# The last 256 rows of a hybrid block on 8 cores: one unit of 256 rows made into two of 128

**Trace summary.** How to read it: one execution, slowest core, us unless ns; L and a number is a source line. 1 busy time by engine, 2 the same in 40 slices (tenths; PEclk the granted TensorE clock), 3 DMA queues, 4 the chain that set the end, 5 groups by cost and what they waited for, 6 DMA issues and landing times. The chain is left out here.

```text
span 255.4 us, 5096 instructions; the slowest of 8 cores (251.3 to 255.4 us)
## 1 busy us (share of the span) xinstructions
PE 224.9 (88%) x1648; PEld 155.4 (61%) x1648; DVE 189.4 (74%) x592; ACT 158.6 (62%) x323; POOL 100.3 (39%) x124
## 2 busy tenths in 40 slices
PE   0687996899998999979999999999999998978956
PEld 0434543557555676747577658785786775757745
DVE  5327875799899999998899994468996888342560
ACT  2056895889757777636576564880877567742542
POOL 3177987496525230224599400400203023511220
PEclk9999997999999999999999999999999999999999
DMA  6661256748753695688530000000000000000001
GB/s 168 179 131 17 53 80 126 116 77 124 108 70 59 81 130 86 109 198 111 71 53 1 3 0 6 0 4 0 1 3 1 3 2 3 0 1 3 0 0 44
DMA packets 7978, 14.18 MB, mean 56 GB/s; under 512 B 1130, under 2 KB 2026, under 8 KB 7946
## 3 DMA queue, kind: packets, MB, share of 16 engines
q1 hardware_dynamic: 7104, 12.26, 28.6%
q10 hardware_dynamic: 576, 1.03, 1.4%
q0 software_dynamic: 272, 0.56, 1.3%
HBM read 4.02 MB, written 0.26 MB: 17 GB/s over the span
## 5 line engine op out<-in xcount | busy, mean ns | idle before, releaser
L821 ACT ACTIVATE probs<-shared 128x512 f32<-128x512 f32 (+1 forms) x160 | 78.1, 566 | 37.9 <-PE shared L584 23.1
L1002 DVE CUSTOM_DVE_ANT_0 shared<-shared,future_strip 128x128 f32<-128x128 f32 (+3 forms) x128 | 60.9, 503 | 7.4 <-PE shared L562 7.0
L562 PE MATMUL shared<-k,q 121*128 121x512 f32 (+2 forms) x192 | 58.7, 391 | 3.2 <-issue 2.2
L584 PE MATMUL shared<-q,k 123*128 123x256 f32 x320 | 55.1, 295 | 3.0 <-DMA q<-m_parts 2.0
L584 PEld LDWEIGHTS shared<-q,k 123*128 123x128 f32 x320 | 46.4, 189 | 10.6 <-DMA q<-m_parts 5.6
L1005 DVE TENSOR_REDUCE mx<-shared 128x1 f32<-128x512 f32 x64 | 43.8, 685 | 6.5 <-PE shared L562 6.2
L1224 POOL TENSOR_SCALAR_AFFINE_SELECT probs<-probs 128x256 f32<-128x256 f32 x48 | 20.4, 442 | 60.3 <-ACT probs L821 59.3
L562 PEld LDWEIGHTS shared<-k,q 121*128 121x128 f32 x192 | 32.4, 191 | 16.0 <-issue 8.6
L611 PE MATMUL shared<-probs,v_all 128*32 128x256 f32 (+1 forms) x640 | 38.4, 363 | 1.0 <-POOL probs L1224 1.0
L611 PEld LDWEIGHTS shared<-probs,v_all 128*32 128x32 f32 x640 | 17.1, 109 | 15.7 <-issue 3.5
L1162 POOL TENSOR_TENSOR rstd<-var_eps,half_neg 128x2 f32<-128x2 f32 (+1 forms) x10 | 8.3, 835 | 43.8 <-DVE var_eps L930 43.8
(11 more groups left out here) (152 smaller groups left out, 339.7 us busy)
## 6 DMA issues: line engine op xcount, KB each, us to landing
q<-rope SPq DMA_DIRECT2D x12, 256.0 KB
q<-cont SPq DMA_DIRECT2D x24, 64.0 KB
k<-cont SPq DMA_DIRECT2D x24, 64.0 KB
k<-rope SPq DMA_DIRECT2D x6, 256.0 KB, 6.0
k<-probs SPq DMA_DIRECT2D x6, 256.0 KB, 5.6
table<-rope_table SPq DMA_DIRECT2D x2, 512.0 KB, 7.3
w_early<-early ACTq DMA_DIRECT2D x1, 640.0 KB, 8.9
xs<-x SPq DMA_DIRECT2D x2, 256.0 KB, 4.5
```

Of the source, the lines that this page charges most:

```text
L562: give(nc.tensor.matmul(ps[:, 0:wide], q_stack[i // HB][0:FLAG_ROW + 1, HG * g + h, i % HB * P:(i % HB + 1) * P], k_stack[kh][0:FLAG_ROW + ...
L584: ins = nc.tensor.matmul(ps[:, hh * Q:(hh + 1) * Q], k_stack[j // HB][0:NROW, h, j % HB * P:(j % HB + 1) * P], q_stack[c * Q // H][0:NROW, ...
L821: freed(nc.scalar.activation(dst, src, ACT.Exp, scale=SCALE), "step", n)
L1002: ins = nc.vector.tensor_tensor_reduce(ps, ps, future_strip[:, H - width:H], 1.0, NEVER, ALU.add, ALU.max, accum_out=dst)
```

**Old kernel.**

| | us |
|---|---|
| time, median of 3 runs (lowest, highest) | 256.27 (255.89, 256.91) |
| time of the profiled execution | 257.26 |
| its span on the slowest core (core 2) | 255.4 |
| spans of all cores | 251.3 to 255.4 |
| PE busy | 224.9 (88%) |
| DVE busy | 189.4 (74%) |
| ACT busy | 158.6 (62%) |
| POOL busy | 100.3 (39%) |

**Computes.**

```python
x = x + attention(_layernorm(x))   # 16 heads, content dim 8 + rope dim 32, causal
x = x + ffn(_layernorm(x))         # 128 -> 512, gelu, 512 -> 128, ternary weights
x = x + rwkv(_layernorm(x))
x = x + ffn(_layernorm(x))         # the same weights again

# rwkv, per sequence of 1024 rows
xs = jnp.pad(x, ((0, 0), (1, 0), (0, 0)))[:, :-1]
xm = x * time_mix + xs * (1.0 - time_mix)
k, v, r = xm @ Wk.T, xm @ Wv.T, xm @ Wr.T
k = jnp.exp(jnp.minimum(k, 60.0)); kv = k * v
wkv = _wkv(decay, first_w, kv, 0.0)        # S_t = decay * S_{t-1} + y_t, a scan over the rows
wk = _wkv(decay, first_w, k, 1e-16)        # eps + first_w * y + S_{t-1}
return (jax.nn.sigmoid(r) * (wkv / wk)) @ Wo.T
```

**Patch.** The last 256 rows are two units, 2 and 3, of one block each, and `project:3` still serves both. Every buffer has own columns for each (`UNIT_COLS`, and `GATE_COLS` for the buffers of RWKV's end, which only had room for 256 columns), so unit 3 waits for unit 1 where it needs its columns, and never for unit 2 but for the edge and the state. `ratio` on VectorE becomes three jobs, `ratio` (the numerator), `inverse` and `mixed`, which the list can put apart. The lists of all five engines are written anew, from their first lines on. The core of the diff:

```diff
-UNITS = [(0, HB), (HB, QB), (HB + QB, QB)]
+UNITS = [(0, HB), (HB, QB), (HB + QB, 1), (HB + QB + 1, 1)]
+NPART = len(UNITS)
+UNIT_COLS = [0, 0, 2 * P, 3 * P]
+GATE_COLS = [0, 0, 0, P]
+FFN_BEFORE = {(1, 1): (0, 1), (2, 1): (0, 1), (3, 1): (0, 1), (1, 2): (1, 1), (2, 2): (2, 1), (3, 2): (3, 1)}
...
 SP_TABLE = """
-content_fill:1:0 content_fill:2:0 content_fill:3:0 content_fill:1:1 content_fill:3:1 content_fill:0:0 content_fill:2:1 fill:8 content_fill:0:1 split:0
+content_fill:1:0 content_fill:0:0 content_fill:3:0 content_fill:3:1 content_fill:1:1 content_fill:2:0 content_fill:2:1 content_fill:0:1 fill:8 split:0
...
-second_content:13:1 split:7 fill:14 ternary_load late_load split:8 second_content:14:0 second_content:14:1 fill:15 split:9 second_content:15:0
+second_content:13:1 split:7 fill:14 ternary_load split:8 late_load second_content:14:0 second_content:14:1 fill:15 split:9 second_content:15:0
...
+def xn_rows(name):
+
+    first = 0 if name.startswith("pro") else UNIT_COLS[int(name[-1])] // P
+    return range(first, first + ln_rows(name).stop - ln_rows(name).start)
...
-        hid, xf_even, xf_odd, kmin, ek, kv, w12_sb, above, below, w_own, w_former, wk0, wk, er, mixed = under(
+        hid, xf, kmin, ek, kv, w12_sb, above, below, w_own, w_former, wk0, wk, er, mixed = under(
...
+        def cols_of(u):
+            return slice(UNIT_COLS[u], UNIT_COLS[u] + widths[u])
+
+        def gate_cols(u):
+            return slice(GATE_COLS[u], GATE_COLS[u] + widths[u])
...
             def exp_k(u):
-                W = widths[u]
                 read(act, "rk", u)
                 if u > 0:
-                    act.wait_ge(scanned, 2 * u)
-                nc.scalar.activation(ek[:, 0:W], kmin[:, 0:W], ACT.Exp).then_inc(exp_done, 1)
+                    act.wait_ge(scanned, 2)
+                nc.scalar.activation(ek[:, cols_of(u)], kmin[:, cols_of(u)], ACT.Exp).then_inc(exp_done, 1)
...
-            def ratio(u):
-                W = widths[u]
+            def numerator(u):
                 dve.wait_ge(scanned, 2 * u + 2)
-                nc.vector.scalar_tensor_tensor(num, kv[:, 0:W], first_w[:, 0:1], skv[u][:, 0:W], ALU.mult, ALU.add).then_inc(num_ready, 1)
+                nc.vector.scalar_tensor_tensor(num[:, gate_cols(u)], kv[:, cols_of(u)], first_w[:, 0:1], skv[u][:, 0:widths[u]],
+                                               ALU.mult, ALU.add).then_inc(num_ready, 1)
+
+            def inverse(u):
                 dve.wait_ge(wk_ready, u)
-                nc.vector.reciprocal(wk, wk).then_inc(rec_ready, 1)
+                nc.vector.reciprocal(wk[:, gate_cols(u)], wk[:, gate_cols(u)]).then_inc(rec_ready, 1)
+
+            def mix(u):
                 dve.wait_ge(rec_ready, u)
                 dve.wait_ge(gated, u)
                 if u > 1:
-                    full(dve, "rwkv_out", u - 1)
-                nc.vector.tensor_tensor(mixed, num, wk, ALU.mult).then_inc(mixed_ready, 1)
+                    full(dve, "rwkv_out", 1)
+                nc.vector.tensor_tensor(mixed[:, gate_cols(u)], num[:, gate_cols(u)], wk[:, gate_cols(u)], ALU.mult).then_inc(mixed_ready, 1)
...
-            sp.wait_ge(stored, 16 * 2)
+            sp.wait_ge(stored, 16 * (NPART - 1))
```

More of the change, by code:

```diff
@@ L152 @@
[L152 to L155 removed]
+turned:pro0 qT_copy:0 kvT_copy:0 swap:0 swap:1 swap:2 high:0 turned:pro1 content_high:0:1 content_high:0:0 v_copy:0 stacked:0:0 stacked:0:1 high:1
@@ L426, in x_ready @@
                 start, n = UNITS[int(u)]
-                for c in range(start // QB, (start + n) // QB):
+                for c in range(start // QB, (start + n - 1) // QB + 1):
                     read(eng, "project", c)
@@ L1151, in _ @@
                 elif kind == "ratio":
-                    ratio(*at)
+                    numerator(*at)
+                elif kind == "inverse":
+                    inverse(*at)
+                elif kind == "mixed":
+                    mix(*at)
                 elif kind == "rwkv_add":
```

266 lines of the change are left out of this document (138 added, 128 removed).

**Outcome.** Faster: a run takes 1.5% less time than it did.

| | before | after |
|---|---|---|
| median of the runs, us | 256.59 (255.89 to 257.06, 4 runs) | 252.52 (252.33 to 253.00, 4 runs) |
| profiled execution, us | 257.26 | 252.68 |
| span of the slowest core | 255.4 (core 2) | 250.9 (core 4) |
| ratio after to before | | 0.9846, 95% interval 0.9817 to 0.9876 |

The change makes the kernel 1.5% faster. The forecast was 253.7 us with a range from 251.9 to 256.6. The time lies inside, 1.2 us under the forecast, and nearest to rival 1 (252.7 us). Three readings show where the 4.5 us of the span went.

The account below looks back on a forecast made before the run. VectorE was taken as the bound from 50 to 60 us, TensorE from 140 to 160, then a waiting chain in the tail. Terms -2.1 -0.2 -0.25 = -2.55 from the 256.27 us median gave 253.7, range 251.9 to 256.6.

Parts of the forecast that it names:

- rival 1: Tail: second unit's RWKV hides behind the first's, mixes no later than today, tail 1.3 us shorter; 252.7 us, chance 0.15.
- (a): Start: group 3's k moves from fifth to fourth transfer lot, so core 2's first score product starts 2.1 us earlier.
- 0.83 in the clock of 40 to 50 us: Start: TensorE's mean granted clock before the change, whose disappearance was named as a sign of the start's gain.
- upper bound of 3 us: Start: the most it could gain, if the fallen clock of 40 to 50 us goes with the wait.
- carried to the end: Whole kernel: core 2 starts its scores 2.06 us after core 3 and ends 2.5 us later, so the delay persists.
- pair of spans: Whole kernel: core 2's 255.4 us against core 3's 252.9, taken as evidence that the start's gain lasts.
- (b): Middle, 60 to 226 us: same jobs in new lists, -0.2 us, with bounds of -1.3 to +1.3 us.
- VectorE is the bound there, so I count nothing: Middle, 115.23 us: no gain counted for loading late weights after the maxima, though TensorE waits 1.34 us there.
- (c): Tail as two units of 128 rows: -0.25 us, with bounds of -1.3 to +1.7 us.
- some twelve gaps of 0.03: Tail: gaps added between VectorE's instructions from first kv to second mix, in a queue summed to 6.9 us.
- Rival 2: Start's gain isn't carried: another wait stands there or another core becomes slowest; 255.1 or 255.8 us, chance 0.25.
- Rival 3: Tail, slower: TensorE's clock falls after 3.4 us idle ahead of unit 2's output product, costing 1.6 or 3.2 us; chance 0.10.

Follow-up runs that it names:

- e2: The kernel before with only the transfer lots of group 3's k and group 1's k exchanged; 253.87 us, ratio 0.9897 to the kernel before.
- e1: The changed kernel with the exchange of group 3's k and group 1's k transfer lots undone; 256.37 us, ratio 0.9994 to the kernel before.
- e5: The changed kernel with both transfer lots of group 3 (q and k) issued first of all; 250.97 us, ratio 0.9763 to the kernel before.
- e14: The changed kernel with six unread products of ones on TensorE in its wait ahead of the first score product; 252.11 us, ratio 0.9832 to the kernel before.
- e13: The changed kernel with SyncE's load of the late weights ahead of the maxima of stage 8 again; 253.72 us, ratio 0.9869 to the kernel before.

**Why the prediction was right and where it was not.**

**The time** was inside the range and on the right side. But the profiled execution lost 4.6 us and the median 4.1, where the sum had 2.55: the range holds the time because it reaches over rival 1, and the sum for the forecast itself was too small, above all in the tail.

**(a) The start** had the right cause and a wrong companion. The exchange of the lots is what the lists win: e2 shows step (a) to the letter, and e1 loses it again. The step that failed is "Is TensorE there by then? Its eight restacking products end at ... 39.73 us". The sum took this end as fixed and moved only the transfer. With all lists new it ended at 36.79, the first product at 39.19 instead of the forecast 39.86, and the wait of 2.40 us stayed, where under 0.5 had been forecast. The "0.83 in the clock of 40 to 50 us" was to disappear: it became 0.89 on core 4 and 0.83 on core 6, and disappeared on the others. The upper bound of 3 us held: it was 2.77.

By the Trainium skill, DMA: Bandwidth & Descriptors, section Anatomy of one DMA, with about 2 us fixed for a transfer on another issuing path, the whole wait would go. It did not: on core 4 the fourth lot's issue ended at 32.62 + 4.21/2 = 34.73 us and the product started 4.46 us later, the even cores' lag of before. The measurement decides.

**Was the delay "carried to the end"?** Partly. The pair of spans (cores 2 and 3 before) mixed three things: the wait, the fallen clock and the even cores' later transfers; and core 3 had two falls of its own, at 112 us and in the tail. e5 and e14 separate them: in the changed kernel 1.0 of 2.4 us of wait is carried on even cores, none of 0.9 on odd ones, and a fallen clock costs another 0.8 to 1.3. The carried part goes with VectorE's wait for the first score (0.7 us on undisturbed even cores, none on odd ones), not with TensorE's.

**(b) The middle**, forecast at -0.2: +0.40 between the slowest cores of the two executions, inside its bounds. The sum of (a) and (b) was right to 0.1 us (the projection's add ended 2.37 us earlier, forecast 2.3), by luck: the errors cancel, -0.67 in (a) and +0.6 in (b). The late weights behind the maxima, counted at nothing, are worth 0.9 to 1.1 us of a core's head by e13. "VectorE is the bound there, so I count nothing" was wrong.

**(c) The tail** is the term that was mis-sized: -0.25 forecast, -1.97 measured. Each step against its forecast, from the end of the projection's add or of the step before:

| step | forecast | measured |
|---|---|---|
| to the first kv | 12.2 | 12.05 |
| first kv to the end of the second mix | 6.9 | 5.36 |
| to the end of unit 1's FFN product | 2.3 | 2.33 |
| to the end of the last add | 5.2 | 5.11 |
| sum | 26.6 | 24.85 |

Three of four are right to 0.15 us, and most lengths of half-width instructions were too: reciprocal 0.95 forecast and 0.94 measured, scan 0.46 and 0.47, add 0.30 and 0.28; the numerator was 0.47 and 0.38. What failed is how they were strung together, "with some twelve gaps of 0.03". But for 0.04 us behind each pair of edges there are no gaps; the instructions overlap. The listed lengths on core 4 from first kv to second mix sum to 6.25 us, and they take 5.36. So of the 1.6 us between the sum's 6.96 and the measured 5.36 the overlap makes 0.9, the gaps that were added 0.36, and shorter lengths, of the numerators above all, 0.35. The rows of before held the sign of it: 0.42 + 0.21 + 0.75 + 0.73 + 0.77 + 1.74 + 0.42 = 5.04 us of listed work in the measured 4.89. The second mix is thus 17.41 us behind the projection's add, not later than before (18.06), and that is rival 1's condition. It is 0.65 us earlier, just what the tail gained over rival 1's 1.3.

The 128-column add took 0.28 us, between the 0.30 of the rows and the estimate of 0.26 by the Trainium skill, VectorE: DVE Perf Modes, section The TRN2 errata. A fixed cost per instruction shows in the rows, 278 ns for half of 419; as consecutive instructions overlap, only a part of it is paid here.

**The rivals.** Rival 1 (0.15) is what happened in the tail, with 1.97 instead of 1.3 us. Rival 2 (0.25) is half true: a wait does stand where group 3's was, it is the same one, and VectorE's own jobs cover a part of it. Rival 3 did not happen. Its idle time of 3.4 us ahead of unit 2's output product was 0.34 us: by the overlap the mix came a good microsecond earlier than forecast, relative to the projection, and unit 1's hidden products ahead of it, which waited for the tanh that frees their bank, ended later. No core's clock fell inside the tail.

**What to carry to other kernels.**

For a queue of short instructions on one engine, add up the start-to-start distances of the rows, not the lengths, and test the method on a queue that the trace already has. A transfer brought forward pays only as far as the engine behind it is late for another reason: ask which engine is next, and compare cores with the same clock before taking a difference of spans for the price of a wait. A long idle stretch of TensorE can cost more than its own length, as fallen clock (4.8 us of it in e1 made even heads 5.0 to 5.7 us longer than none in e5), so take it away first, by moving the transfer (e5), before tuning what follows.
